# An autoencoder kernel on one core: the last chunks' logits in two alternating sets of PSUM banks, the weights loaded from ScalarE's queue, and x and y moved two chunks at a time

## Chip, cores and metric

The kernel runs on one core of one Trainium2 chip. The metric is the device time of one execution in microseconds (us). Everything is float32.

## What is computed

```python
# r_x: (1024, 10202) float32, w: (10202, 32), b: (32,)
h = jax.nn.sigmoid(x @ w + b)
y_pred = jax.nn.sigmoid(h @ w.T)
```

The input x and the output y have 41.8 MB each, w has 1.3 MB, and the hidden layer is only 32 wide. So 85 MB are moved in all.

## The kernel before, in words

**Tiles, chunks and rounds.** The 1024 rows are eight tiles of 128 rows. A tile's 10202 columns are five chunks of 2048 columns (the fifth has 2010). A chunk is four rounds of four 128x128 blocks. `x_sb` and `y_sb` hold two tiles each, as ten slots of one chunk (8192 bytes a partition and slot).

**The encoder.** For each round TensorE transposes four blocks of x into one of three PSUM banks (`turn`, L312), VectorE copies that bank to `turned` (L241, the last round L244 and L245), and TensorE multiplies the copy with `w_sb` and accumulates into `sum_ps` (`add`, L320). After a tile's last round VectorE copies the four partial sums out (`copy_quarters`, L251), TensorE adds them up (`add_quarters`, L327), and ScalarE takes the sigmoid with the bias into `h_sb` (`hidden`, L195).

**The decoder.** For each chunk TensorE makes four matmuls of 512 columns into the four banks of `logit_ps` (`decode`, L338). ScalarE turns them into y with two activations of 1024 columns a partition (`probs`, L181), and between the two it issues the store of the chunk before (`store`, L170). All eight PSUM banks are in use: three for turning, one for the sums, four for the logits.

**Order.** TensorE's order is written out by hand: in the step of chunk c of tile t it turns that chunk, adds the chunk before, and decodes a chunk that lies some five steps back (`LATE` = 2: a tile's last two chunks are decoded in the first two steps of the tile after the next). When x is used up, seven decodes are left (chunks 3 and 4 of tile 6 and all of tile 7). Each of them waits until ScalarE has emptied `logit_ps` (`pe.wait_ge(probs_ready, ...)`).

**Queues.** SyncE (SP) issues the four loads of w, 256 KB each into 32 partitions (L132), then the ten loads of the first two tiles of x (L123), and from there one chunk's load of tile t+2 each time TensorE has turned that chunk of tile t. ScalarE (ACT) issues the bias (L208), the last rows of w (`w_end_loads`, L211), and the stores. VectorE's first instruction is `w_rows(0)` (L260): it waits for all four loads of w and transposes a third of it; the copies of the turned blocks are queued behind it. `w_raw`, where w lands, is the space of the last two slots of `y_sb`.

Of the kernel before, what the change touches and what calls it, by code (L numbers as in the profile page):

```python
# [5 lines left out]
def rec_autoencoder(nc: bass.Bass, x: bass.AP, w: bass.AP, b: bass.AP, y: bass.AP):  # L6
# [35 lines left out]
    x_tiles = x.rearrange("(t p) v -> t p v", p=P)  # L42
    y_tiles = y.rearrange("(t p) v -> t p v", p=P)

    def chunk_cols(c):
        return slice(c * CHUNK, min(V, (c + 1) * CHUNK))

    ctx = ExitStack()
    with ctx:
        def sb(name, shape, dt=f32):  # L50
# [25 lines left out]
        turn_ps = [pb(f"turn_ps{i}", [P, BANK]) for i in range(TURN_BANKS)]  # L76
        sum_ps = pb("sum_ps", [P, BANK])
        logit_ps = pb("logit_ps", [P, G * BANK])

        w_padded = sem("w_padded")  # L80
# [37 lines left out]
        @block.sync  # L118
        def _(sp):
            def load(t, parity, c):  # L120
                cols = chunk_cols(c)
                slot = parity * CHUNKS + c
                sp.dma_start(x_sb[:, slot, 0:cols.stop - cols.start],  # L123
                             x_tiles[t, :, cols]).then_inc(x_loaded[slot], 16)

            def tile_step(t, parity):
                for c in range(CHUNKS):
                    sp.wait_ge(round_turned, ROUNDS * t + (c + 1) * CHUNK_ROUNDS)
                    load(t + 2, parity, c)

            for to, rows in w_loads:
                sp.dma_start(to, rows).then_inc(w_loaded, 16)  # L132
            for t in range(2):
                for c in range(CHUNKS):
# [4 lines left out]
            for slot in range(2 * CHUNKS):  # L139
                sp.wait_ge(stored[slot], 16 * TILES // 2)  # L140

        @block.gpsimd
        def _(pool):
# [20 lines left out]
        @block.scalar  # L164
        def _(act):
            def store(t, parity, c):
                cols = chunk_cols(c)
                slot = parity * CHUNKS + c
                act.wait_ge(probs_ready, EVACS * (CHUNKS * t + c + 1))
                act.dma_start(y_tiles[t, :, cols],  # L170
                              y_sb[:, slot, 0:cols.stop - cols.start]).then_inc(stored[slot], 16)

            def probs(t, parity, c, uses):
                slot = parity * CHUNKS + c
                if uses is not None:
                    act.wait_ge(stored[slot], 16 * uses)
                act.wait_ge(logits_ready, CHUNKS * t + c + 1)  # L177
                cols = y_sb[:, slot, :].rearrange("p (k g j) -> p g k j", g=G, j=D)
                for e in range(EVACS):
                    per = G // EVACS  # L180
                    nc.scalar.activation(  # L181
                        cols[:, e * per:(e + 1) * per, :, :],
                        logit_ps[:, e * per * BANK:(e + 1) * per * BANK].rearrange(
                            "p (g k j) -> p g k j", g=per, j=D),
                        ACT.Sigmoid).then_inc(probs_ready, 1)
# [12 lines left out]
            def tile_step(t, parity, late_uses, uses):  # L198
                for c in range(CHUNKS):
                    if c == 1:  # L200
                        hidden(t - 1, 1 - parity)
                    if c < LATE:
                        probs(t - 2, parity, CHUNKS - LATE + c, late_uses)
                    else:
                        probs(t - 1, 1 - parity, c - LATE, uses)

            for g in range(G):
                act.dma_start(bias[g * D:(g + 1) * D, 0:1], b.rearrange("(d o) -> d o", o=1)).then_inc(bias_loaded, 16)  # L208
            act.wait_ge(w_padded, 1)
            for to, rows in w_end_loads:  # L210
                act.dma_start(to, rows).then_inc(w_end_loaded, 16)  # L211
            act.wait_ge(consts_ready, 1)
            nc.scalar.activation(warm[0:1, 0:1], ident[0:1, 0:1], ACT.Sigmoid)  # L213
            act.wait_ge(bias_loaded, 16 * G)
            hidden(0, 0)
            for c in range(CHUNKS - LATE):
                probs(0, 0, c, None)
            tile_step(2, 0, None, None)
            tile_step(3, 1, None, 1)
            with act.Fori(0, (TILES - 4) // 2) as i:  # L220
                tile_step(2 * i + 4, 0, i + 1, i + 1)
                tile_step(2 * i + 5, 1, i + 1, i + 2)
            last = (TILES - 1) % 2
            probs(TILES - 2, 1 - last, CHUNKS - LATE, TILES // 2 - 1)
            hidden(TILES - 1, last)
            for c in range(CHUNKS - LATE + 1, CHUNKS):
                probs(TILES - 2, 1 - last, c, TILES // 2 - 1)
            for c in range(CHUNKS):
                probs(TILES - 1, last, c, TILES // 2 - 1)
            store(TILES - 1, last, CHUNKS - 1)  # L230

        @block.vector
# [64 lines left out]
        def _(pe):  # L297
            def turn(t, parity, use, c, started):

                slot = parity * CHUNKS + c  # L300
                pe.wait_ge(x_loaded[slot], 16 * use)
# [28 lines left out]
            def decode(t, parity, c, first):  # L330
                if c == 0:
                    pe.wait_ge(h_ready, t + 1)
                if not first:
                    pe.wait_ge(probs_ready, EVACS * (CHUNKS * t + c))
                for g in range(G):
                    at = slice(g * D, (g + 1) * D)
                    cols = w_cols[at, c * CHUNK_BLOCKS:(c + 1) * CHUNK_BLOCKS, :].rearrange("d k j -> d (k j)")
                    ins = nc.tensor.matmul(logit_ps[:, g * BANK:(g + 1) * BANK], h_sb[at, parity, :], cols,  # L338
                                           start=True, stop=True)
                ins.then_inc(logits_ready, 1)  # L340

# [69 lines left out]
```

## Time and profile before

| | |
|---|---|
| Median of three runs | 215.66 us (215.18 to 215.93) |
| Profiled execution, its own time | 215.16 us |
| Its span in the trace | 213.3 us |
| TensorE busy | 175.3 us, 82% of the span |
| VectorE, ScalarE busy | 113.2 us, 81.9 us |
| Moved by DMA | 85.06 MB, 399 GB/s over the span |
| The two large queues' share of the 16 DMA engines | 49.7% and 47.5% |

The span is the time from the first to the last instruction in the trace; 1.9 us of the execution lie around it. Queue q1 is SyncE's, q10 ScalarE's. A load or store of one chunk is one transfer of 1 MB; the DMA engines carry it as packets, one for each partition's row, and end it with small packets that tell of the landing.

### The profile page before, as it was taken

How to read it: one execution, taken by the hardware profiler on the slowest of the kernel's cores; microseconds unless marked ns; L12 is line 12 of the kernel's file. 1: busy time of each engine (PE TensorE's matmuls, PEld its weight loads, DVE VectorE, ACT ScalarE, POOL GpSimd, SP SyncE). 2: the span in 40 equal slices, each digit the busy share in tenths (PEclk: the TensorE clock that was granted, in tenths of full speed). 3: DMA queues.
4: the chain of work that ended last, by engine and by line, in shares of the span. 5: the costliest groups of instructions: out<-in, count | busy, mean ns of one | idle time of the engine just before them, and what ended most of it. 6: DMA issues, size and time to landing. Idle time of an engine off the chain costs nothing.

```text
span 213.3 us, 5610 instructions
## 1 busy us (share of the span) xinstructions
PE 175.3 (82%) x2256; PEld 118.3 (55%) x2256; DVE 113.2 (53%) x182; ACT 81.9 (38%) x90; POOL 3.0 (1%) x12
## 2 busy tenths in 40 slices
PE   0059877899999999999999999999999998356430
PEld 0057666657676776676676677767766764010000
DVE  0339899966764675467556746664665562000000
ACT  0200000035543553454355435444545453743450
POOL 5000000000000000000000000000000000000000
PEclk9999999999999999999999999999999999755555
DMA  6999999999999999999999999999999999999567
GB/s 149 274 365 424 421 419 420 424 414 422 426 425 424 420 424 427 419 425 419 432 422 430 422 425 429 422 433 419 433 422 430 420 415 416 418 416 383 227 287 308
DMA packets 12170, 85.06 MB, mean 399 GB/s; under 512 B 1599, under 2 KB 1599, under 8 KB 3966
## 3 DMA queue, kind: packets, MB, share of 16 engines
q1 hardware_dynamic: 6080, 42.84, 49.7%
q10 hardware_dynamic: 6078, 42.05, 47.5%
q8 instruction: 9, 0.15, 0.3%
q14 instruction: 3, 0.02, 0.0%
HBM read 43.09 MB, written 41.79 MB: 398 GB/s over the span
## 4 chain that ended last, share of the span: by engine, by line
PE 75%; issue 6%; ACT 5%; DMA 5%; DVE 5%; SPq 1%; ACTq 0%; DVEq 0%
PE turn_ps L312 34%; PE logit_ps L338 23%; PE sum_ps L320 17%; ACT y_sb L181 5%; DMA x_sb<-in_r_x_dram 5%; DVE turned L241 4%; SPq L132 1%; DVE w_sb L260 1%; PE sum_ps L327 1%; DVE w_cols L266 0%; ACTq L170 0%; DVE turned L245 0%; DVEq L239 0%; ACTq L177 0%; ACTq L220 0%
## 5 line engine op out<-in xcount | busy, mean ns | idle before, releaser
L241 DVE COPY turned<-turn_ps 128x512 f32<-128x512 f32 x152 | 94.6, 683 | 54.9 <-PE turn_ps L312 54.8
L181 ACT ACTIVATE y_sb<-logit_ps 128x1024 f32<-128x1024 f32 x80 | 77.6, 1022 | 87.4 <-PE logit_ps L338 87.4
L312 PE MATMUL turn_ps<-ident,x_sb 128*128 128x128 f32 (+1 forms) x640 | 86.8, 283 | 16.8 <-DMA x_sb<-in_r_x_dram 13.0
L312 PEld LDWEIGHTS turn_ps<-ident,x_sb 128*128 128x128 f32 (+1 forms) x640 | 70.0, 143 | 46.4 <-issue 35.1
L338 PE MATMUL logit_ps<-w_cols,h_sb 32*128 32x512 f32 x320 | 50.9, 708 | 13.4 <-ACT y_sb L181 13.4
L320 PE MATMUL sum_ps<-turned,w_sb 128*32 128x128 f32 (+1 forms) x1280 | 43.3, 276 | 0.5 <-ACT h_sb L195 0.5
L320 PEld LDWEIGHTS sum_ps<-turned,w_sb 128*32 128x32 f32 (+1 forms) x1280 | 32.5, 109 | 11.5 <-ACT h_sb L195 5.3
L338 PEld LDWEIGHTS logit_ps<-w_cols,h_sb 32*128 32x128 f32 x320 | 13.5, 198 | 27.5 <-ACT y_sb L181 18.0
L195 ACT ACTIVATE h_sb<-sum_ps,bias 128x128 f32<-128x128 f32 x8 | 2.9, 368 | 32.8 <-PE sum_ps L327 32.8
L260 DVE STREAM_TRANSPOSE w_sb<-y_sb 128x1024 f32<-128x1024 f32 x3 | 6.1, 2048 | 9.0 <-DMA y_sb<-in_L_rec_w_dram 9.0
L266 DVE STREAM_TRANSPOSE w_cols<-y_sb 128x1024 f32<-128x1024 f32 x3 | 5.9, 1973 | 0.0
L244 DVE COPY turned<-turn_ps 128x384 f32<-128x384 f32 x8 | 4.4, 550 | 0.0
L213 ACT ACT_TABLE_LOAD x1 | 1.3, 1283 | 5.9 <-issue 5.9
L251 DVE COPY quarters<-sum_ps 128x128 f32<-128x128 f32 x8 | 2.3, 292 | 2.3 <-PE sum_ps L320 2.0
L327 PE MATMUL sum_ps<-quarters,same_d 128*128 128x128 f32 x16 | 3.2, 281 | 0.0
L327 PEld LDWEIGHTS sum_ps<-quarters,same_d 128*128 128x128 f32 x16 | 2.4, 191 | 0.8 <-issue 0.8
L245 DVE COPY turned<-turn_ps 90x128 f32<-90x128 f32 x8 | 2.2, 278 | 0.0
L158 POOL TENSOR_SCALAR_AFFINE_SELECT same_d<-same_d 128x128 f32<-128x128 f32 x4 | 1.2, 308 | 0.6
L151 POOL MEMSET y_sb<- 128x1024 f32 x1 | 1.0, 951 | 0.3 <-POOLq L400 0.3
L153 POOL TENSOR_SCALAR_AFFINE_SELECT ident<-ident 128x128 f32<-128x128 f32 x1 | 0.3, 292 | 0.2 <-POOL ident L152 0.2
L213 ACT ACTIVATE warm<-ident 1x1 f32<-1x1 f32 x1 | 0.2, 202 | 0.0
L155 POOL MEMSET same_d<- 128x128 f32 x1 | 0.2, 204 | 0.1
(5 smaller groups left out, 0.6 us busy)
## 6 DMA issues: line engine op xcount, KB each, us to landing
x_sb<-in_r_x_dram SPq DMA_DIRECT2D x32, 1024.0 KB, 21.8
out_dram<-y_sb ACTq DMA_DIRECT2D x32, 1024.0 KB, 17.4
x_sb<-in_r_x_dram SPq DMA_DIRECT2D x8, 1005.0 KB, 24.1
out_dram<-y_sb ACTq DMA_DIRECT2D x8, 1005.0 KB, 17.2
y_sb<-in_L_rec_w_dram SPq DMA_DIRECT2D x4, 256.0 KB, 5.0
y_sb<-in_L_rec_w_dram ACTq DMA_DIRECT2D x4, 60.0 KB
bias<-in_L_rec_b_dram ACTq DMA_DIRECT2D x4, 0.1 KB, 4.7
y_sb<-in_L_rec_w_dram ACTq DMA_DIRECT2D x2, 4.0 KB
```

Of the source, the lines that this page charges most:

```text
L181: nc.scalar.activation(cols[:, e * per:(e + 1) * per, :, :], logit_ps[:, e * per * BANK:(e + 1) * per * BANK].rearrange("p (g k j) -> p g ...
L195: nc.scalar.activation(h_sb[:, parity, :], sum_ps[:, P:2 * P], ACT.Sigmoid, bias=bias[:, 0:1]).then_inc(h_ready, 1)
L241: nc.vector.tensor_copy(turned[:, slot, :], bank[:, :]).then_inc(round_copied, 1)
L244: nc.vector.tensor_copy(turned[:, slot, 0:whole], bank[:, 0:whole])
L245: nc.vector.tensor_copy(turned[0:LAST, slot, whole:], bank[0:LAST, whole:]).then_inc(round_copied, 1)
L251: nc.vector.tensor_copy(quarters[:, :], sum_ps[:, 0:P]).then_inc(quarters_copied, 1)
L260: nc.vector.transpose(w_sb[:, blocks, :].rearrange("p i d -> p d i"), w_raw[:, m, :, :].rearrange("p j d -> p d j")).then_inc(w_rows_ready, 1)
L266: nc.vector.transpose(w_cols[:, blocks, :].rearrange("p i j -> p j i"), w_raw[:, m, :, :]).then_inc(w_cols_ready, 1)
L312: ins = nc.tensor.transpose(bank[0:n, j * P:(j + 1) * P], x_sb[:, slot, at:at + n], ident[:, :])
L320: ins = nc.tensor.matmul(sum_ps[j * D:(j + 1) * D, 0:P], w_sb[0:n, ROUND * r + j, :], turned[0:n, (parity * ROUNDS + r) % TURNED, j * P:(j ...
L327: nc.tensor.matmul(sum_ps[:, P:2 * P], same_d[:, :], quarters[:, :], start=True, stop=True).then_inc(sum_ready, 1)
L338: ins = nc.tensor.matmul(logit_ps[:, g * BANK:(g + 1) * BANK], h_sb[at, parity, :], cols, start=True, stop=True)
```

## The change

There are three edits.

1. **Logits of the last seven decodes.** `turn_ps` and `sum_ps` become parts of one tensor of four banks, `work_ps`. When nothing is left to turn or sum, the decodes alternate between `logit_ps` and `work_ps`, and each waits for the evacuation of the decode two before it instead of the last one (`behind` = 1).
2. **Weights.** The four loads of w move from the head of SyncE's queue to the head of ScalarE's, and the bias goes behind all of w.
3. **Transfers.** Chunks 0 and 1, and chunks 2 and 3, of a tile are loaded by one transfer, and stored by one: 16384 contiguous bytes a partition in place of 8192. Chunk 4 still goes alone. The load of a pair waits until both chunks have been turned, TensorE waits for the pair before it turns its first chunk, and the store of a pair is issued in the `probs` of the chunk behind it.

```diff
             def load(t, parity, c):
-                cols = chunk_cols(c)
+
+                cols = slice(c * CHUNK, min(V, (c + 2) * CHUNK))
                 slot = parity * CHUNKS + c
-                sp.dma_start(x_sb[:, slot, 0:cols.stop - cols.start],
-                             x_tiles[t, :, cols]).then_inc(x_loaded[slot], 16)
+                to = x_sb[:, slot:parity * CHUNKS + min(CHUNKS, c + 2), :].rearrange("p a b -> p (a b)")
+                sp.dma_start(to[:, 0:cols.stop - cols.start], x_tiles[t, :, cols]).then_inc(x_loaded[slot], 16)
 
             def tile_step(t, parity):
-                for c in range(CHUNKS):
-                    sp.wait_ge(round_turned, ROUNDS * t + (c + 1) * CHUNK_ROUNDS)
+                for c in range(0, CHUNKS, 2):
+                    sp.wait_ge(round_turned, ROUNDS * t + min(CHUNKS, c + 2) * CHUNK_ROUNDS)
                     load(t + 2, parity, c)
 
-            for to, rows in w_loads:
-                sp.dma_start(to, rows).then_inc(w_loaded, 16)
...
             def store(t, parity, c):
-                cols = chunk_cols(c)
+
+                if c % 2 or c == CHUNKS - 1:
+                    first = c - c % 2
+                    cols = slice(first * CHUNK, min(V, (c + 1) * CHUNK))
+                    slot = parity * CHUNKS + first
+                    act.wait_ge(probs_ready, EVACS * (CHUNKS * t + c + 1))
+                    out = y_sb[:, slot:parity * CHUNKS + c + 1, :].rearrange("p a b -> p (a b)")
+                    act.dma_start(y_tiles[t, :, cols], out[:, 0:cols.stop - cols.start]).then_inc(stored[slot], 16)
...
-            for g in range(G):
-                act.dma_start(bias[g * D:(g + 1) * D, 0:1], b.rearrange("(d o) -> d o", o=1)).then_inc(bias_loaded, 16)
+            for to, rows in w_loads:
+                act.dma_start(to, rows).then_inc(w_loaded, 16)
             act.wait_ge(w_padded, 1)
             for to, rows in w_end_loads:
                 act.dma_start(to, rows).then_inc(w_end_loaded, 16)
+            for g in range(G):
+                act.dma_start(bias[g * D:(g + 1) * D, 0:1], b.rearrange("(d o) -> d o", o=1)).then_inc(bias_loaded, 16)
...
             last = (TILES - 1) % 2
-            probs(TILES - 2, 1 - last, CHUNKS - LATE, TILES // 2 - 1)
             hidden(TILES - 1, last)
-            for c in range(CHUNKS - LATE + 1, CHUNKS):
-                probs(TILES - 2, 1 - last, c, TILES // 2 - 1)
+            probs(TILES - 2, 1 - last, CHUNKS - 2, TILES // 2 - 1)
+            probs(TILES - 2, 1 - last, CHUNKS - 1, TILES // 2 - 1, work_ps)
             for c in range(CHUNKS):
-                probs(TILES - 1, last, c, TILES // 2 - 1)
+                probs(TILES - 1, last, c, TILES // 2 - 1, work_ps if c % 2 else logit_ps)
             store(TILES - 1, last, CHUNKS - 1)
...
             add(TILES - 1, last, CHUNKS - 1)
-            decode(TILES - 2, 1 - last, CHUNKS - LATE, False)
+            decode(TILES - 2, 1 - last, CHUNKS - 2, False)
             add_quarters(TILES - 1)
-            decode(TILES - 2, 1 - last, CHUNKS - LATE + 1, False)
+
+            pe.wait_ge(round_copied, ROUNDS * TILES)
+            pe.wait_ge(h_ready, TILES)
+            decode(TILES - 2, 1 - last, CHUNKS - 1, True, work_ps)
             for c in range(CHUNKS):
-                decode(TILES - 1, last, c, False)
+                decode(TILES - 1, last, c, False, work_ps if c % 2 else logit_ps, 1)
```

How the instructions stand at the two ends of the program: first the head of ScalarE's program (L170 and L173 are stores), before:

```order
L208 DMA bias<-in_L_rec_b_dram 32x1 x4
L211 DMA y_sb<-in_L_rec_w_dram 15x1024 x4
L211 DMA y_sb<-in_L_rec_w_dram 1x1024 x2
L211 DMA y_sb<-in_L_rec_w_dram 1x832
L213 ACT_TABLE_LOAD
```

and of the change:

```order
L210 DMA y_sb<-in_L_rec_w_dram 32x2x1024 x4
L213 DMA y_sb<-in_L_rec_w_dram 15x1024 x4
L213 DMA y_sb<-in_L_rec_w_dram 1x1024 x2
L213 DMA y_sb<-in_L_rec_w_dram 1x832
L215 DMA bias<-in_L_rec_b_dram 32x1 x4
L217 ACT_TABLE_LOAD
```

The loads of w now stand on the queue that ScalarE issues on, ahead of the bias, while SyncE's queue begins with the first pair of x.

The end of ScalarE's program, tile 6's chunk 3 to tile 7's last chunk, before:

```order
L195 ACTIVATE h_sb<-sum_ps,bias 128x128
L181 ACTIVATE y_sb<-logit_ps 128x2x16x32
L170 DMA out_dram<-y_sb 128x2048
L181 ACTIVATE y_sb<-logit_ps 128x2x16x32 x2
L170 DMA out_dram<-y_sb 128x2010
L181 ACTIVATE y_sb<-logit_ps 128x2x16x32 x2
L170 DMA out_dram<-y_sb 128x2048
L181 ACTIVATE y_sb<-logit_ps 128x2x16x32 x2
L170 DMA out_dram<-y_sb 128x2048
```

and of the change (from the same `hidden`; its last store, of chunk 4, follows):

```order
L197 ACTIVATE h_sb<-work_ps,bias 128x128
L183 ACTIVATE y_sb<-logit_ps 128x2x16x32 x2
L183 ACTIVATE y_sb<-work_ps 128x2x16x32
L173 DMA out_dram<-y_sb 128x4096
L183 ACTIVATE y_sb<-work_ps 128x2x16x32
L183 ACTIVATE y_sb<-logit_ps 128x2x16x32
L173 DMA out_dram<-y_sb 128x2010
L183 ACTIVATE y_sb<-logit_ps 128x2x16x32
L183 ACTIVATE y_sb<-work_ps 128x2x16x32 x2
L183 ACTIVATE y_sb<-logit_ps 128x2x16x32
L173 DMA out_dram<-y_sb 128x4096
```

The hidden layer now comes ahead of tile 6's chunk 3, the activations read the two sets in turn, and stores of 4096 columns stand at every second chunk.

## Rows read from the trace of the kernel before

**Rows 1.** The page: 40 slices, busy tenths, clock and GB/s.
```profile
PE   0059877899999999999999999999999998356430
PEclk9999999999999999999999999999999999755555
GB/s 149 274 365 424 421 419 420 424 414 422 426 425 424 420 424 427 419 425 419 432 422 430 422 425 429 422 433 419 433 422 430 420 415 416 418 416 383 227 287 308
```

**Rows 2.** Last load of x, issued 134.14: size, us to landing.
```profile
x_sb<-in_r_x_dram SPq DMA_DIRECT2D x1, 1005.0 KB, 33.9
```

**Rows 3.** Timeline: second store, last chunk turned, tile 6's chunk 3, last hidden layer.
```profile
52.35 0.37 ACTq L170 DMA_DIRECT2D out_dram<-y_sb  x1
...
173.77 2.10 PE L312 MATMUL turn_ps<-ident,x_sb 128*128 128x128 f32 x16
...
180.01 1.14 PE L338 MATMUL logit_ps<-w_cols,h_sb 32*128 32x512 f32 x8 [1.04 <-ACT y_sb L181]
181.08 0.49 PE L327 MATMUL sum_ps<-quarters,same_d 128*128 128x128 f32 x2
...
183.10 0.37 ACT L195 ACTIVATE h_sb<-sum_ps,bias 128x128 f32<-128x128 f32 x1
```

**Rows 4.** Waits: engine, for whom, us in total, times, longest.
```profile
PE turn_ps L312 <- DMA x_sb<-in_r_x_dram: 13.0, 1, 13.0
```

**Rows 5.** Timeline of the tail, one decode and evacuation: start us, us, work.
```profile
195.52 2.09 PE L338 MATMUL logit_ps<-w_cols,h_sb 32*128 32x512 f32 x8 [2.12 <-ACT y_sb L181]
197.73 1.02 ACT L181 ACTIVATE y_sb<-logit_ps 128x1024 f32<-128x1024 f32 x1 [2.27 <-PE logit_ps L338]
197.76 0.34 ACTq L170 DMA_DIRECT2D out_dram<-y_sb  x1
198.65 1.02 ACT L181 ACTIVATE y_sb<-logit_ps 128x1024 f32<-128x1024 f32 x1
...
199.72 2.09 PE L338 MATMUL logit_ps<-w_cols,h_sb 32*128 32x512 f32 x8 [2.12 <-ACT y_sb L181]
...
208.12 0.34 ACTq L170 DMA_DIRECT2D out_dram<-y_sb  x1
```

**Rows 6.** Windows of the tail: us, busy of each engine, clock, DMA share, GB/s.
```profile
196.00:198.00 2.00, 1.61 (x8) 0.03 (x4) 0.00 (x0) 0.27 (x1) 0.00 (x0) 0.50 0.69 282
...
200.00:202.00 2.00, 1.81 (x8) 0.24 (x8) 0.00 (x0) 0.06 (x1) 0.00 (x0) 0.50 0.54 217
...
209.00:210.00 1.00, 0.00 (x0) 0.00 (x0) 0.00 (x0) 0.00 (x0) 0.00 (x0) 0.50 1.05 438
```

**Rows 7.** Stores issued at 193.55, 197.76, 201.97, 206.17, 208.12: size, us to landing.
```profile
out_dram<-y_sb ACTq DMA_DIRECT2D x1, 1024.0 KB, 9.2
...
out_dram<-y_sb ACTq DMA_DIRECT2D x1, 1024.0 KB, 7.5
...
out_dram<-y_sb ACTq DMA_DIRECT2D x1, 1024.0 KB, 5.9
...
out_dram<-y_sb ACTq DMA_DIRECT2D x1, 1024.0 KB, 4.2
...
out_dram<-y_sb ACTq DMA_DIRECT2D x1, 1005.0 KB, 4.8
```

**Rows 8.** Queues, 2 to 5 us: packets, MB, share of 16 engines' time.
```profile
q1 hardware_dynamic: 195, 0.66, 89.1%
q10 hardware_dynamic: 115, 0.00, 3.0%
```

**Rows 9.** Queues, 140 to 150 us.
```profile
q1 hardware_dynamic: 294, 2.13, 50.5%
q10 hardware_dynamic: 293, 2.11, 50.2%
```

**Rows 10.** Timeline of the start: start us, us, work.
```profile
8.95 2.00 DVE L260 STREAM_TRANSPOSE w_sb<-y_sb 128x1024 f32<-128x1024 f32 x1 [8.95 <-DMA y_sb<-in_L_rec_w_dram]
...
13.04 5.66 PE L312 MATMUL turn_ps<-ident,x_sb 128*128 128x128 f32 x32 [13.04 <-DMA x_sb<-in_r_x_dram]
14.17 0.69 DVE L241 COPY turned<-turn_ps 128x512 f32<-128x512 f32 x1 [3.21 <-PE turn_ps L312]
```

**Rows 11.** The page, issues: size, median us from issue to landing.
```profile
y_sb<-in_L_rec_w_dram SPq DMA_DIRECT2D x4, 256.0 KB, 5.0
...
bias<-in_L_rec_b_dram ACTq DMA_DIRECT2D x4, 0.1 KB, 4.7
```

**Rows 12.** Queues, 6 to 12 us.
```profile
q1 hardware_dynamic: 223, 1.44, 87.5%
```

More of the change, by code:

```diff
@@ L43, in rec_autoencoder @@
     y_tiles = y.rearrange("(t p) v -> t p v", p=P)
-    def chunk_cols(c):
-        return slice(c * CHUNK, min(V, (c + 1) * CHUNK))
     ctx = ExitStack()
@@ L74, in rec_autoencoder @@
             "p (m j d) -> p m j d", j=D, d=D)
-        turn_ps = [pb(f"turn_ps{i}", [P, BANK]) for i in range(TURN_BANKS)]
-        sum_ps = pb("sum_ps", [P, BANK])
+        work_ps = pb("work_ps", [P, (TURN_BANKS + 1) * BANK])
+        turn_ps = [work_ps[:, i * BANK:(i + 1) * BANK] for i in range(TURN_BANKS)]
+        sum_ps = work_ps[:, TURN_BANKS * BANK:]
         logit_ps = pb("logit_ps", [P, G * BANK])
@@ L120, in load @@
             def load(t, parity, c):
-                cols = chunk_cols(c)
+                cols = slice(c * CHUNK, min(V, (c + 2) * CHUNK))
                 slot = parity * CHUNKS + c
-                sp.dma_start(x_sb[:, slot, 0:cols.stop - cols.start],
-                             x_tiles[t, :, cols]).then_inc(x_loaded[slot], 16)
+                to = x_sb[:, slot:parity * CHUNKS + min(CHUNKS, c + 2), :].rearrange("p a b -> p (a b)")
+                sp.dma_start(to[:, 0:cols.stop - cols.start], x_tiles[t, :, cols]).then_inc(x_loaded[slot], 16)
             def tile_step(t, parity):
-                for c in range(CHUNKS):
-                    sp.wait_ge(round_turned, ROUNDS * t + (c + 1) * CHUNK_ROUNDS)
+                for c in range(0, CHUNKS, 2):
+                    sp.wait_ge(round_turned, ROUNDS * t + min(CHUNKS, c + 2) * CHUNK_ROUNDS)
                     load(t + 2, parity, c)
-            for to, rows in w_loads:
-                sp.dma_start(to, rows).then_inc(w_loaded, 16)
             for t in range(2):
-                for c in range(CHUNKS):
+                for c in range(0, CHUNKS, 2):
                     load(t, t, c)
@@ L138, in _ @@
                     tile_step(2 * i + e, e)
-            for slot in range(2 * CHUNKS):
-                sp.wait_ge(stored[slot], 16 * TILES // 2)
+            for parity in range(2):
+                for c in range(0, CHUNKS, 2):
+                    sp.wait_ge(stored[parity * CHUNKS + c], 16 * TILES // 2)
         @block.gpsimd
@@ L166, in store, with probs @@
             def store(t, parity, c):
-                cols = chunk_cols(c)
-                slot = parity * CHUNKS + c
[L169 to L175, printed above, removed]
+                if c % 2 or c == CHUNKS - 1:
[5 more added lines that the diff above has]
+                    act.dma_start(y_tiles[t, :, cols], out[:, 0:cols.stop - cols.start]).then_inc(stored[slot], 16)
+            def probs(t, parity, c, uses, logits=logit_ps):
+                slot = parity * CHUNKS + c
+                if uses is not None and c % 2 == 0:
                     act.wait_ge(stored[slot], 16 * uses)
@@ L182, in probs @@
                         cols[:, e * per:(e + 1) * per, :, :],
-                        logit_ps[:, e * per * BANK:(e + 1) * per * BANK].rearrange(
+                        logits[:, e * per * BANK:(e + 1) * per * BANK].rearrange(
                             "p (g k j) -> p g k j", g=per, j=D),
@@ L300, in turn @@
                 slot = parity * CHUNKS + c
-                pe.wait_ge(x_loaded[slot], 16 * use)
+                if c % 2 == 0:
+                    pe.wait_ge(x_loaded[slot], 16 * use)
                 for r in range(c * CHUNK_ROUNDS, (c + 1) * CHUNK_ROUNDS):
@@ L328, in add_quarters, with decode @@
                                  start=True, stop=True).then_inc(sum_ready, 1)
-            def decode(t, parity, c, first):
+            def decode(t, parity, c, first, logits=logit_ps, behind=0):
                 if c == 0:
@@ L333, in decode @@
                 if not first:
-                    pe.wait_ge(probs_ready, EVACS * (CHUNKS * t + c))
+                    pe.wait_ge(probs_ready, EVACS * (CHUNKS * t + c - behind))
                 for g in range(G):
@@ L337, in decode @@
                     cols = w_cols[at, c * CHUNK_BLOCKS:(c + 1) * CHUNK_BLOCKS, :].rearrange("d k j -> d (k j)")
-                    ins = nc.tensor.matmul(logit_ps[:, g * BANK:(g + 1) * BANK], h_sb[at, parity, :], cols,
+                    ins = nc.tensor.matmul(logits[:, g * BANK:(g + 1) * BANK], h_sb[at, parity, :], cols,
                                            start=True, stop=True)
```

## The prediction

> **What bounds the kernel now.** Read the page first. TensorE is busy from slice 3 to the tail, so one is tempted to call it the bound; but the GB/s row stands at 414 to 433 for thirty-three slices, falls only in the last three, and is low in the first three [rows 1]. Both are at work at once: TensorE sets when a chunk is ready, DMA when it is gone. The last load of x shows how far they are apart: issued at 134.1, landed 33.9 us later, at 168.0 [rows 2], and TensorE turned it at 173.8 [rows 3], so the queues are full and TensorE still has what it needs; its only wait for x in the whole run is the first, 13.0 us [rows 4].
>
> The tail looks bound by the chain decode, evacuate, decode: 2.1 us of matmuls at half clock (1.2 GHz, to which it fell when the turning ended [rows 1]), then two activations 0.92 us apart, and only then the next decode, 4.2 us a chunk [rows 5]. The DMA share there is 0.54 to 0.69 [rows 6], which seems to say that the stores wait for ScalarE. But that share is a mean over 16 engines, and a transfer has landed only when the last of them is done. Add the time to landing to each issue: 202.8, 205.3, 207.9, 210.4, 212.9 [rows 7]. The issues are 4.2 us apart, the landings 2.5. A queue that drains at 2.5 us a megabyte while work comes every 4.2 us is working off a backlog, and it reaches its end just as the last store comes. A store that finds little ahead of it lands in 4.2 us, the one issued at 193.55 took 9.2: so at least one DMA engine lags some 5 us behind the rest and is busy to the very end, although the mean falls. Whatever ends the kernel earlier must make this engine's work shorter, not only ScalarE's.
>
> **Two bounds for the sum.** The new end is the later of two: the slowest DMA engine's work, and the production of the last stores. The base is the last landing, 212.9; the span is 0.4 more, the execution another 1.9, and the median of the runs lies 0.5 above the profiled execution (215.66 against 215.16).
>
> **The DMA engine's work.** Pairing removes packets: of the 80 transfers of x and y, 64 become 32, each engine carries 8 rows of a transfer, so 512 data packets of 8192 B become 256 of 16384, and 32 packets that tell of a landing go. A packet's fixed price can be had in two ways. Tiny ones (bias, landings) took 3.0% of 48 us for 115, which is 12.5 ns each [rows 8]. And in the steady stretch an engine carried 2.13 MB in 50.5% of 160 us, 26.4 GB/s, or 310 ns for 8192 B [rows 9], against 299 ns at the highest rate any window shows, 438 GB/s over 16 engines [rows 6]: 11 ns. I take 256 x 11 ns = 2.8 us; the bounds are 0 (the rows are still cut at 8192 B, or the price is not one of packets) and 288 x 12.5 ns = 3.6 us. The Trainium skill (DMA: Bandwidth & Descriptors, Why small descriptors are slow) names a fixed overhead of about 3 cycles a packet; at that page's 850 MHz it is 3.5 ns, and the estimate by it would be 0.9 us instead of 2.8.
>
> The start: the engines are 92% busy from 2 to 5 us, but carry w at 15.4 GB/s each, 266 ns for a row of 4096 B [rows 8], since each load fills 32 partitions. Mixed with x these rows may go faster: between 0 and 16 rows x (266 - 149) ns = 1.9 us. The engines are full, so I take 0.5. The slowest engine is then done at 212.9 - 2.8 - 0.5 = 209.6.
>
> **Weights behind pairs of x.** This is the term that looks harmless. VectorE's first instruction needs all of w; w landed at 8.95, the transpose took 2.00, x came at 13.04 and the first copy ran at 14.17 [rows 10]. All copies are queued behind that transpose, and TensorE can turn three rounds without them, no more. Now both queues begin together. Each engine has 16 rows of w (256 rows of 4096 B over 16), and how the queues share an engine decides. With both full they carry 294 and 293 packets in 10 us [rows 9]; and the bias, 0.1 KB, took 4.7 us to land beside w's 5.0 [rows 11], so a tiny packet waits its turn behind a large one: the turns go by packet, not by byte. So each row of w waits for one packet of x, now 16384 B and 620 ns: 16 x (620 + 266) = 14.2 us. If those packets are as slow as x was from 6 to 12 us, 1.44 MB in 84 us or 17.1 GB/s, they take 958 ns [rows 12]: 19.6 us. That stretch held the narrow loads of w's last rows, so I stay a quarter of the way up, 15.5, from about 2 us: w lands at 17.5 (16.2 to 21.6). The first pair of x is there by 11 or so and no longer decides. The first copy is at 19.5 instead of 14.2; since three banks are already turned, copies then follow each other at once, which returns 0.4 us. Everything on TensorE moves about 5.0 us later (3.7 to 9.1), since from there on it has no wait in which to make it up. The Trainium skill speaks against this edit (same page, Queues, rings and completion order): an engine goes round robin over its queues and changes only at a packet's boundary. By that rule the shift would be the 5.0 above, where sharing by byte would give none; the equal counts of packets agree with it, and no row has queues with packets of 4096 and 16384 B.
>
> Behind this shift, the queues could run dry once: the loads wait for pairs to be turned, and the first store now holds chunks 0 and 1, so it goes where the second went, at 52.35 [rows 3], and 5 us later, near 57. Until then only loads run. TensorE passes a chunk in 4.2 us and its load takes 2.5, so the backlog of the first ten loads melts; a gap of 0 to 3 us near 50 us is possible. The slowest engine, which lags, feels least of it. I put 0; at 3 us the DMA bound would be 212.6.
>
> **The tail.** Hidden now comes first: the sum's matmul ends at 181.6 [rows 3], the sigmoid takes 0.37, so chunk 3's activations run from 182.0 and chunk 4's begin at 184.0. Then the two sets overlap, and a chunk costs the longer of 2.1 us of matmuls at half clock and 1.9 of ScalarE, about 2.1: tile 7's last activation ends at 196.4 instead of 208.1. Production is faster by 11.7 us, and almost none of it counts. What counts is that tile 6's chunks 2 and 3 are now one store, issued at 184.0 where chunk 2 went at 181.3. With the shift that is 189.0. A lone store of 1 MB lands 4.2 us after its issue [rows 7], 2.5 of which are its data, so 1.7 of start and finish; then eight chunks follow without a gap at 2.5 - 0.06: 189.0 + 1.7 + 19.5 = 210.2. This is later than 209.6 and decides: span 210.6, execution 212.5, in terms of the median 213.0. I predict 212.9.
>
> **Rivals.**
> First, w comes early or the engines gain more. If the turns went by byte, a row of w would wait 155 ns: 16 x (266 + 155) = 6.7 us, w at 8.7; then x decides, the shift is near 0, production ends at 205 to 206, and only the DMA work counts, 209.6 down to 207.4 with both upper bounds: 210 to 212.2. Against it stands the bias's 4.7 us. Chance 0.21.
> Second, the pairs do nothing: rows are still carried as 8192 B, or the price sits in bytes. Then w waits 16 x (310 + 266) = 9.2 us, the shift is about -0.5, and the slowest engine ends at 212.9 less 0 to 0.9: 214.8 to 215.7. For it: no row shows a 16384 B packet of x or y. Chance 0.17, most of it within 0.3%.
> Third, on the other side: the weights come so late that the kernel is slower. Each microsecond of shift costs one at the end once production decides; at the slow price of [rows 12] the shift is 9.1, and the last landing 184.0 + 9.1 + 1.7 + 19.5 = 214.3, that is 217.1. It decides from a shift of 8.3, w at 20.8. For it: 17.1 GB/s is what x really got beside w. Against it: only while w's narrow rows crowd a few partitions. Chance 0.11.
> My forecast, a shift of 3 to 7 with packets of 16384 B, 211 to 215, has 0.51.
>
> **How the numbers follow.** A measurement of this kernel tells about 0.3%, 0.65 us. Faster: 0.51 + 0.21 + 0.04 of the second = 0.76. Within 0.3%: 0.13. Slower: 0.11. The range leaves out half of the third rival and the best tenth of the first: 209.8 to 215.9.
>
> **What the new profile would show.** The first STREAM_TRANSPOSE of VectorE released by w near 17.5 instead of 8.95, and the first copy near 19.5. TensorE's last turned chunk near 178.8. In the tail, decodes 2.1 us apart and logits alternating; the last store issued near 201. 256 fewer data packets an engine (some 4100 in all), and a GB/s row some 1% higher. The last landings still 2.5 us a megabyte apart. If the copies start by 15, the term for w is wrong; if the GB/s row stays at 422, the packet's price is; if the last landings come apart, the lag of one engine was not the bound.

## The result and the profile after

The change makes the kernel slower: 220.41 us (219.71 to 220.83, 4 runs) against 215.56 us before (215.18 to 215.93, 4 runs), a ratio of 1.0222 with a 95% interval of 1.0188 to 1.0256. The profiled execution took 220.19 us, 218.4 of them the span. The forecast was 212.9 us, with a range of 209.8 to 215.9 and a chance of 0.11 for slower.

The page of the changed kernel, 40 slices of 5.46 us:

```profile
PE   0050787789999999999999999999999999764000
...
GB/s 206 317 336 279 355 424 417 429 423 319 339 336 396 360 429 420 427 430 428 417 428 438 428 429 429 421 436 432 426 425 434 423 431 421 407 396 426 420 393 50
```

Against [rows 1] two things are new. The rate is low for the first five slices instead of three, and there is a hole from the tenth slice to the fourteenth (49 to 76 us), where the kernel before ran at 420 to 426. The end, in turn, is full almost to the last slice. VectorE, as the next lines show, waits 20.5 us for w where it waited 9.0.

The start, as a timeline (start us, us, work):

```profile
11.79 2.79 PE L316 MATMUL work_ps<-ident,x_sb 128*128 128x128 f32 x12 [11.79 <-DMA x_sb<-in_r_x_dram]
...
20.52 2.02 DVE L263 STREAM_TRANSPOSE w_sb<-y_sb 128x1024 f32<-128x1024 f32 x1 [20.52 <-DMA y_sb<-in_L_rec_w_dram]
...
22.44 2.54 DVE L244 COPY turned<-work_ps 128x512 f32<-128x512 f32 x4
...
23.14 3.80 PE L316 MATMUL work_ps<-ident,x_sb 128*128 128x128 f32 x20 [8.56 <-DVE turned L244]
...
181.88 2.10 PE L316 MATMUL work_ps<-ident,x_sb 128*128 128x128 f32 x16
```

x was there at 11.8, TensorE turned three rounds and stood still for 8.6 us. The first copy came at 22.4 instead of 14.2 [rows 10], which is 8.3 us later, and the last chunk was turned at 181.9 instead of 173.8 [rows 3]: 8.1 us of the shift are still there 160 us later.

The tail (same columns) and the last two stores' size and time to landing, issued at 201.10 and 202.93:

```profile
197.45 1.14 PE L343 MATMUL work_ps<-w_cols,h_sb 32*128 32x512 f32 x8 [0.69 <-ACT y_sb L183]
199.01 2.06 ACT L183 ACTIVATE y_sb<-work_ps 128x1024 f32<-128x1024 f32 x2
...
out_dram<-y_sb ACTq DMA_DIRECT2D x1, 2048.0 KB, 14.4
...
out_dram<-y_sb ACTq DMA_DIRECT2D x1, 1005.0 KB, 15.0
```

A decode comes every 1.83 us, paced by ScalarE's two activations. The eight matmuls take 1.14 us, since the granted clock is still at 2.4 GHz here; in the kernel before it had fallen to 1.2 GHz and they took 2.09 [rows 5]. Production ends at 203, in spite of the shift five microseconds earlier than before. And yet the last stores wait 14 to 15 us for their landing. So the end is DMA's, and what has to be explained is why DMA ended 5 us later, at 217.9 instead of 212.9, with the same bytes to move.

### The profile page after: what moved, and what is told of

It is laid out like the page before. It is cut to its first block, busy times and chain, and to the rows that moved or that the text cites. A ratio compares the mean times of both kernels' runs of the same rounds, so it can differ in the third digit from the quotient of the medians.

```text
span 218.4 us, 5509 instructions
## 1 busy us (share of the span) xinstructions
PE 170.9 (78%) x2256; PEld 118.1 (54%) x2256; DVE 113.0 (52%) x182; ACT 81.3 (37%) x90; POOL 3.0 (1%) x12
## 4 chain that ended last, share of the span: by engine, by line
PE 68%; DMA 8%; ACT 5%; issue 5%; DVE 5%; ACTq 1%; DVEq 0%
PE work_ps L316 34%; PE work_ps L324 17%; PE logit_ps L343 17%; DMA y_sb<-in_L_rec_w_dram 8%; ACT y_sb L183 5%; DVE turned L244 3%; DVE w_sb L263 2%; PE work_ps L331 1%; ACTq L210 1%; DVE w_cols L269 0%; ACTq L173 0%; ACT h_sb L197 0%; DVE turned L248 0%; DVEq L242 0%; ACTq L224 0%
## 5 line engine op out<-in xcount | busy, mean ns | idle before, releaser
L244 DVE COPY turned<-work_ps 128x512 f32<-128x512 f32 x152 | 94.5, 681 | 51.6 <-PE work_ps L316 51.6
L316 PE MATMUL work_ps<-ident,x_sb 128*128 128x128 f32 (+1 forms) x640 | 87.7, 285 | 24.0 <-DVE turned L244 12.2
L316 PEld LDWEIGHTS work_ps<-ident,x_sb 128*128 128x128 f32 (+1 forms) x640 | 70.9, 144 | 53.6 <-issue 33.9
L183 ACT ACTIVATE y_sb<-logit_ps 128x1024 f32<-128x1024 f32 x74 | 72.0, 1030 | 73.2 <-PE logit_ps L343 73.2
L343 PE MATMUL logit_ps<-w_cols,h_sb 32*128 32x512 f32 x296 | 42.2, 639 | 3.1 <-ACT y_sb L183 3.1
L324 PE MATMUL work_ps<-turned,w_sb 128*32 128x128 f32 (+1 forms) x1280 | 43.3, 276 | 0.5 <-ACT h_sb L197 0.5
L324 PEld LDWEIGHTS work_ps<-turned,w_sb 128*32 128x32 f32 (+1 forms) x1280 | 32.5, 109 | 11.5 <-ACT h_sb L197 5.3
L263 DVE STREAM_TRANSPOSE w_sb<-y_sb 128x1024 f32<-128x1024 f32 x3 | 6.1, 2048 | 20.5 <-DMA y_sb<-in_L_rec_w_dram 20.5
L183 ACT ACTIVATE y_sb<-work_ps 128x1024 f32<-128x1024 f32 x6 | 6.0, 1094 | 0.0
L343 PE MATMUL work_ps<-w_cols,h_sb 32*128 32x512 f32 x24 | 3.4, 638 | 1.8 <-ACT y_sb L183 1.3
L247 DVE COPY turned<-work_ps 128x384 f32<-128x384 f32 x8 | 4.4, 546 | 0.0
## 6 DMA issues: line engine op xcount, KB each, us to landing
x_sb<-in_r_x_dram SPq DMA_DIRECT2D x16, 2048.0 KB, 18.2
out_dram<-y_sb ACTq DMA_DIRECT2D x8, 1005.0 KB, 19.7
```

The source lines that it names most:

```text
L183: nc.scalar.activation(cols[:, e * per:(e + 1) * per, :, :], logits[:, e * per * BANK:(e + 1) * per * BANK].rearrange("p (g k j) -> p g k ...
L244: nc.vector.tensor_copy(turned[:, slot, :], bank[:, :]).then_inc(round_copied, 1)
L247: nc.vector.tensor_copy(turned[:, slot, 0:whole], bank[:, 0:whole])
L263: nc.vector.transpose(w_sb[:, blocks, :].rearrange("p i d -> p d i"), w_raw[:, m, :, :].rearrange("p j d -> p d j")).then_inc(w_rows_ready, 1)
L316: ins = nc.tensor.transpose(bank[0:n, j * P:(j + 1) * P], x_sb[:, slot, at:at + n], ident[:, :])
L324: ins = nc.tensor.matmul(sum_ps[j * D:(j + 1) * D, 0:P], w_sb[0:n, ROUND * r + j, :], turned[0:n, (parity * ROUNDS + r) % TURNED, j * P:(j ...
```

## The experiments

Each kernel was timed beside the kernel before on the same chip. Ratios are to the kernel before, with their 95% interval. They come from three chips, on which the kernel before had medians of 215.6 to 215.8 us (215.56 beside the change), so a difference between the medians of two kernels below is good to some 0.3 us.

| Kernel | pairs | w | sets in the tail | median us | ratio |
|---|---|---|---|---|---|
| `tail_only` | none | SyncE | two | 215.66 | 0.9994 (0.9981 to 1.0007) |
| `w_only` | none | ScalarE | one | 218.91 | 1.0134 (1.0088 to 1.0180) |
| `pairs_only` | x and y | SyncE | one | 219.39 | 1.0167 (1.0139 to 1.0194) |
| `all_but_w` | x and y | SyncE | two | 214.75 | 0.9953 (0.9926 to 0.9979) |
| `w_and_tail` | none | ScalarE | two | 218.71 | 1.0126 (1.0093 to 1.0159) |
| `shift_only` | x and y | SyncE, copies held back | two | 219.06 | 1.0156 (1.0139 to 1.0173) |
| `w_alone_first` | x and y | ScalarE, x waits | two | 215.19 | 0.9968 (0.9946 to 0.9989) |
| `x_pairs_w_tail` | x | ScalarE | two | 222.82 | 1.0341 (1.0323 to 1.0360) |
| `y_pairs_w_tail` | y | ScalarE | two | 221.17 | 1.0277 (1.0237 to 1.0317) |
| `x_single_start` | all but the first | SyncE | two | 213.67 | 0.9917 (0.9897 to 0.9938) |
| `w_split` | x and y | both | two | 214.37 | 0.9950 (0.9926 to 0.9975) |
| `split_single` | all but the first | both | two | 213.38 | 0.9887 (0.9871 to 0.9904) |

### The three edits apart

Theory A was: w waits behind large packets of x, this shifts all compute, and the shift makes DMA run dry near 50 us. Theory B: the pairs do that by themselves. The edits are those of the change, each taken from its diff, alone or left out.

`all_but_w` puts the four loads back, and with them the bias, which is again at the head of ScalarE's queue:

```diff
+            for to, rows in w_loads:
+                sp.dma_start(to, rows).then_inc(w_loaded, 16)
             for t in range(2):
                 for c in range(0, CHUNKS, 2):
                     load(t, t, c)
```

> The change with the weights' edit undone: the four loads of w are again at the head of SyncE's queue, ahead of the first pair of x. Theory A (the turns of the two queues: a row of w waits for a packet of 16384 B) has w landed near 9 instead of 20.5 us and VectorE's first copy near 17 instead of 22.4, the gap in the GB/s row around 50 to 75 us nearly closed, and a time of 212.5 to 214.5 us, faster than the kernel before. Theory B (the pairs make the gap by themselves: loads wait for two chunks, the first store comes a chunk late) has w landed near 9 too, but the gap still there and a time of 217 us or more.

w landed at 8.4, the copies began at 16.8, and the time was 214.75 us, 0.25 above theory A's range. The weights' edit is therefore worth 5.7 us beside the other two (220.41 against 214.75), and is what turns a small gain into a loss. Theory B is out as the main cause, though a small hole is left (below).

`w_only` is the kernel before with edit 2 alone.

> The kernel before with the weights' edit alone, so w shares the engines with x in packets of 8192 B. Theory A: w lands at 16 x (about 400 for a packet of x + 200 for a row of w) from 2 us, 11.5 to 13 us, the first copy at 13.5 to 15, and the time is within 1 us of before. Theory B: the same, since there are no pairs. If w lands at 18 or later, it is not the size of x's packets that makes it late but the queue.

Both theories missed this one: w landed at 15.8 even with x in packets of 8192 B, and the kernel lost 3.2 us. Its last store is issued at 212.48 instead of 208.12 [rows 5], and it lands 4.4 us later, where it was 4.8, so in this tail the shift goes straight to the end. With the alternating sets, as `w_and_tail`, the loss is nearly the same, 3.1 us, but it is then DMA's (below). Why w was so late is taken up below.

`pairs_only` is edit 3 alone.

> The kernel before with the pairs alone, for x and y. Theory A: x's first pair lands near 15.4, so all starts 2.4 us late; packets cost 7 ns less each, 1.8 us; the engine that lags decides the end: 213 to 215.5 us. Theory B: a gap of several us at 50 to 75 us, 217 us or more.

219.39 us: theory A's time missed by 3.9, and theory B's time was met, but not by its hole, for the rate was 416 GB/s from 50 to 65 us and 411 from 65 to 80. The first pair shifts all by 2.8 us, and in the old tail, 4.2 us a chunk, the last pair can go only when its second chunk is done. DMA stands still for it, and then has 2 MB ahead of the very last store. A window before that pair is issued (us, busy of PE, PEld, DVE, ACT and POOL, clock, DMA share, GB/s), and size and us to landing of the last two stores, issued at 207.46 and 209.41:

```profile
205.00:207.00 2.00, 1.78 (x8) 0.52 (x8) 0.00 (x0) 0.17 (x1) 0.00 (x0) 0.50 0.00 0
...
out_dram<-y_sb ACTq DMA_DIRECT2D x1, 2048.0 KB, 6.3
...
out_dram<-y_sb ACTq DMA_DIRECT2D x1, 1005.0 KB, 6.8
```

209.41 + 6.8 = 216.2, where before it was 208.12 + 4.8 = 212.9 [rows 7]. With the alternating sets the same pairs take 214.75: the edit of the tail, worth nothing alone, is worth 4.6 us beside the pairs.

`tail_only` is edit 1 alone.

> The kernel before with the alternating sets alone. As in the prediction, the slowest DMA engine is busy to the end, so both theories have the last store issued near 196 instead of 208, its landing 16 us later, and the time within 0.7 us of before. If the decode chain was the bound instead, it is 5 us faster or more.

215.66 us, a ratio of 0.9994: nothing. The last store was issued at 195.24, 12.9 us earlier than before, and landed 18.2 us later. Its windows (columns as in the last fence) show what it waits for:

```profile
196.00:198.00 2.00, 0.00 (x0) 0.00 (x0) 0.00 (x0) 0.00 (x0) 0.00 (x0) 0.50 1.02 422
...
209.00:210.00 1.00, 0.00 (x0) 0.00 (x0) 0.00 (x0) 0.00 (x0) 0.00 (x0) 0.50 0.06 25
...
out_dram<-y_sb ACTq DMA_DIRECT2D x1, 1005.0 KB, 18.2
```

A share of 0.06 is one engine of sixteen, and it moves 25 GB/s, about what an engine carried in the steady stretch: the others are done, and a single DMA engine works off what is left, almost to the end of the span at 213.9. This is the lag that the prediction read out of the landings, seen directly. The changed kernel ends the same way, with 0.06 and 24 GB/s at 215 us.

### Why w is late: the queues take turns by packet

`w_alone_first` is the change with one wait more:

```diff
+            sp.wait_ge(w_loaded, 16 * len(w_loads))
             for t in range(2):
                 for c in range(0, CHUNKS, 2):
                     load(t, t, c)
```

> The change, with one wait more: SyncE issues its first load of x only when w has landed. w stays on ScalarE's queue. If it is the sharing of the engines that makes w late (theory A), w lands near 8.5 us and the first pair of x near 16, all later work starts 2.5 to 3.5 us later than in the kernel before instead of 8, the hole in the GB/s row around 50 to 75 us nearly closes, and the time is 214.5 to 216.5 us. If ScalarE's queue itself is slow for w (rival), w lands after 12 and the time stays above 218.

w landed at 7.7 from the same queue of ScalarE, the first pair at 15.4, and the time was 215.19 us, within theory A's range. So it is not the queue that is slow, but sharing the engines. How they share is to be read in the changed kernel's queues (packets, MB, share of 16 engines' time), first 2 to 5 us, then 6 to 12:

```profile
q1 hardware_dynamic: 35, 0.57, 60.3%
...
q10 hardware_dynamic: 36, 0.15, 14.3%
...
q1 hardware_dynamic: 112, 1.57, 81.7%
q10 hardware_dynamic: 115, 0.34, 18.1%
```

35 packets against 36 and 112 against 115, but 0.57 MB against 0.15 and 1.57 against 0.34: equal numbers, unequal bytes. The Trainium skill (DMA: Bandwidth & Descriptors, Queues, rings and completion order) has an engine go round its queues and change only at a packet's end. The equal counts agree with it. A packet of x takes 831 ns (0.57 MB in 60.3% of 48 us is 19.7 GB/s), a row of w some 190. 16 rows of w at 831 + 190 ns are 16.3 us, from 2 us on 18.3. The rest up to 20.5 would fit the small packets taking turns of their own: of the 112 and 115, 96 are rows of x and 83 rows of w (by their sizes), so 16 and 32 are small ones. No run tried it alone.

`w_only` fits the same count. Its queues moved 160 packets each from 6 to 12 us, 1.16 MB of x in 70.2% of the engines' time and 0.53 MB of w in 32.1%. So a packet of x of 8192 B takes 476 ns and a row of w 238 (small packets counted in), where 400 and 200 had been expected. 16 turns are 11.4 us, w at 13.4; with four turns more, one for each load's landing, it is 15.3, and 15.8 was measured. So halving x's packets brings w in 4.7 us earlier, but not to where it lands without sharing.

The next two show the same turns in the steady stretch. `x_pairs_w_tail` and `y_pairs_w_tail` are the change with one side's transfers put back to single chunks, as in the `-` lines of its diff for `store` and for `load`.

> The change without the pairs of y: each chunk of y is stored alone, one chunk earlier for even chunks, x goes in pairs, w from ScalarE's queue. The start is that of the change: w near 20.5 us, the copies at 22.4. Theory A (the cost comes from the hole around 50 to 75 us): the first store goes 4 us earlier, the hole shrinks by 2 us or more, and the time is 217 to 219 us although the stores' packets are again of 8192 B. Rival (the cost is made in the first 27 us, by mixed packets): 220 us or more.

> The change without the pairs of x: x is loaded chunk by chunk in rows of 8192 B, y is stored in pairs, w from ScalarE's queue. w lands near 15.8 us as in the run of the weights' edit alone, the copies start at 17.7, a shift of 4. Theory A: a hole of 1 to 3 us is left since the first store is late, and the time is 215.5 to 218 us. Rival (pairs of y cost in themselves, in the steady stretch): 219 us or more.

Both are slower than the change, 222.82 and 221.17 us, and theory A's expectation of both failed. The rival for `y_pairs_w_tail`, a cost in the steady stretch, held. The rival for `x_pairs_w_tail` had the time right but not the place: its first 27 us are those of the change (296 GB/s against 297). Where only y is paired, a store's packet is twice as long as a load's, and the loads get the smaller part. The pages' issues of `y_pairs_w_tail` (size, median us to landing), its waits of TensorE for x, and a window:

```profile
x_sb<-in_r_x_dram SPq DMA_DIRECT2D x32, 1024.0 KB, 22.4
out_dram<-y_sb ACTq DMA_DIRECT2D x16, 2048.0 KB, 11.6
...
PE work_ps L315 <- DMA x_sb<-in_r_x_dram: 16.4, 5, 8.5
...
186.00:190.00 4.00, 4.00 (x60) 2.71 (x62) 2.55 (x5) 0.01 (x1) 0.00 (x0) 1.00 0.04 14
```

In 140 to 150 us the stores moved 2.53 MB and the loads 1.85, where the kernel before had 2.11 and 2.13 [rows 9]. TensorE, which never waited for x after the start [rows 4], now waits for it four times more, 7.9 us in all beside the first 8.5: 1.3, 3.4 and 1.4 us between 148 and 163 us, and 1.8 at 184. The last load, issued at 138.0, took 47.7 us to land. There is no hole near 50 us (425 GB/s from 50 to 65); it has moved to 180 to 190 us (256 GB/s from 180 to 186, then 14), where the stores have caught up, only the last load is left, which lands at 185.7, and then DMA has almost nothing to do.

Where only x is paired it is the stores that fall behind (median time to landing 20.5 us for 1 MB, against 12.4 for the 2 MB of x). The hole is there although the first store is issued at 56.9 instead of 60.4, with 309 and 431 GB/s from 50 to 65 and 65 to 80 us against 324 and 387 in the change. At 425 GB/s that is 3.9 us lacking instead of 4.9, so the late first store makes 1.0 us of the hole. The rest goes with the shift and with loads that may be issued only when a pair has been turned: with single loads and a shift of 4 us there is no hole (`w_and_tail`, below), and none with pairs and a shift of less than 1 us (`x_single_start`, below). No run has single loads at a shift of 8, so how much is due to each is open. Nor is it settled why `x_pairs_w_tail` ends 2.4 us after the change: one engine alone is at work for its last 5 us, and for nearly 4 in the change.

### What the lateness costs: the start and the hole

Two costs were possible: less is moved in the first 27 us, or DMA runs dry later. Each was made alone. `shift_only` is `all_but_w` with VectorE kept busy:

```diff
             w_rows(0)
+            for i in range(6):
+                nc.vector.transpose(y_sb[:, i, 0:D * D].rearrange("p (i j) -> p j i", j=D), w_raw[:, 0, :, :])
             for r in range(ROUNDS):
```

> The change with w back at the head of SyncE's queue, so the transfers start as in that kernel (214.75 us), but VectorE makes six transposes of 128x1024 of no use before its first copy: the copies start near 22.4 us as in the change, a shift of 5.6. Theory A (the shift makes DMA run out of work near 50 us): a hole near 50 to 65 us as in the change, and 217.5 to 219.5 us. Theory S (the cost is made in the first 27 us, where w and x share the engines): 215 to 216 us.

`w_and_tail` is the change without its pairs.

> The kernel before with the weights' edit and the alternating sets, without pairs. The tail's decodes no longer wait, so the shift of 4 us costs nothing by itself, and without pairs DMA does not run out of work; what is left is what the first 27 us lose by w and x sharing the engines: 0.86 MB less moved by then, 2 us. Theory S: 217 to 218.5 us. Theory A alone: 215.3 to 216.3 us.

Both costs are real: `shift_only` took 219.06 us, within theory A's range, and `w_and_tail` 218.71, 0.2 above theory S's. The windows of four kernels (columns as above): 0 to 27, 50 to 65 and 65 to 80 us of the change,

```profile
0.00:27.00 27.00, 6.66 (x37) 6.12 (x41) 6.14 (x8) 1.49 (x2) 3.02 (x12) 1.00 0.95 297
50.00:65.00 15.00, 14.99 (x212) 10.02 (x213) 10.58 (x17) 6.17 (x7) 0.00 (x0) 1.00 0.88 324
65.00:80.00 15.00, 15.00 (x216) 10.79 (x214) 9.61 (x16) 7.78 (x9) 0.00 (x0) 1.00 0.99 387
```

of `all_but_w`,

```profile
0.00:27.00 27.00, 10.15 (x113) 9.16 (x114) 11.60 (x14) 1.49 (x2) 3.02 (x12) 1.00 0.93 327
50.00:65.00 15.00, 14.98 (x190) 10.18 (x188) 10.07 (x16) 8.13 (x9) 0.00 (x0) 1.00 1.00 406
65.00:80.00 15.00, 15.00 (x215) 10.04 (x213) 9.69 (x18) 5.82 (x6) 0.00 (x0) 1.00 1.00 416
```

of `shift_only`,

```profile
0.00:27.00 27.00, 8.16 (x67) 7.42 (x68) 17.92 (x16) 1.49 (x2) 3.02 (x12) 1.00 0.93 328
50.00:65.00 15.00, 14.97 (x190) 9.99 (x183) 10.48 (x17) 7.41 (x8) 0.00 (x0) 1.00 0.85 303
65.00:80.00 15.00, 15.00 (x214) 10.10 (x212) 9.04 (x16) 6.54 (x8) 0.00 (x0) 1.00 1.00 405
```

of `w_and_tail`, with the first 27 us of `tail_only` behind it:

```profile
0.00:27.00 27.00, 10.28 (x77) 9.06 (x77) 9.84 (x12) 1.49 (x2) 3.04 (x12) 1.00 0.95 285
50.00:65.00 15.00, 14.98 (x203) 10.00 (x206) 11.26 (x18) 7.19 (x9) 0.00 (x0) 1.00 1.01 423
...
0.00:27.00 27.00, 12.94 (x149) 11.68 (x152) 13.58 (x18) 1.49 (x2) 3.02 (x12) 1.00 0.94 326
```

and three stretches within the hole of the change:

```profile
53.00:54.50 1.50, 1.50 (x28) 1.18 (x30) 1.50 (x4) 1.07 (x2) 0.00 (x0) 1.00 0.20 76
54.50:55.00 0.50, 0.50 (x24) 0.33 (x13) 0.50 (x2) 0.00 (x0) 0.00 (x0) 1.00 0.00 0
...
60.00:65.00 5.00, 4.99 (x64) 3.33 (x61) 2.78 (x5) 2.29 (x3) 0.00 (x0) 1.00 1.00 329
```

Turn the missing rate into time at 425 GB/s. `shift_only` moves as much as `all_but_w` in 27 us (328, 327) and lacks 15 x 103/425 + 15 x 11/425 = 4.0 us in the hole; it is 219.06 - 214.75 = 4.3 us slower. `w_and_tail` has no hole (423) and lacks 27 x 41/425 = 2.6 us at the start; against `tail_only` it is 218.71 - 215.66 = 3.1 us slower. The change lacks 27 x 30/425 = 1.9 us at the start and 15 x 82/425 + 15 x 29/425 = 3.9 in the hole against `all_but_w`, 5.8 in all; it is 5.7 us slower. The account closes. The single costs add up to more, 7.4. Two reasons can be argued and were not tried: `w_and_tail` loses more at the start (2.6) than the change (1.9), and a queue that has moved less by 27 us has more left when the hole comes. `shift_only` had its first copy at 20.92, not at 22.4 as meant, so its shift is 4.2 us beside `all_but_w` and the change's 5.7.

Note the column of the share. At 0 to 27 us it is 0.95 in the change, higher than in `all_but_w` (0.93), while 9% less is moved: packets of x and w on one engine in turns are each slow, and a slow packet counts as busy.

The same column splits the hole. Against 425 GB/s all through, the change lacks 4.9 us in it (15 x 101/425 + 15 x 38/425). By its shares of 0.88 and 0.99, about 1.9 us of them are engines without work: the pair of x issued at 45.95 is done by 54.5, the next is issued only at 54.26, and from 54.5 to 55.0 no engine moves anything. The other 3.0 us are engines that are busy but slow, as from 60 to 65 us, a share of 1.00 at 329 GB/s. Why packets are slow there is open.

### Versions that beat both

`x_single_start` is `all_but_w` with tile 0's first two chunks loaded apart (TensorE then waits for each of them), `w_split` is `all_but_w` with w on both queues and the bias behind it, and `split_single`, whose loads are shown, is both edits:

```diff
+            for c in range(2):
+                sp.dma_start(x_sb[:, c, :], x_tiles[0, :, c * CHUNK:(c + 1) * CHUNK]).then_inc(x_loaded[c], 16)
             for t in range(2):
-                for c in range(0, CHUNKS, 2):
+                for c in range(2 - 2 * t, CHUNKS, 2):
                     load(t, t, c)
...
-            for to, rows in w_loads:
+            for to, rows in w_loads[:2]:
                 sp.dma_start(to, rows).then_inc(w_loaded, 16)
...
+            for to, rows in w_loads[2:]:
+                act.dma_start(to, rows).then_inc(w_loaded, 16)
```

> The change with w back at the head of SyncE's queue, and tile 0's chunks 0 and 1 loaded one by one. The first chunk lands near 13, the copies start near 14.2 as in the kernel before, 2.6 us ahead of the same kernel with a first pair. Theory A (the loss comes through the shift, as DMA runs out of work near 50 us): what is left of the hole closes and the time is 213.0 to 214.3 us. Rival (the lagging DMA engine alone decides): within 0.4 us of the 214.75 us of the kernel with a first pair.

> The change with w's four loads at the head of both queues, two on SyncE's and two on ScalarE's, ahead of x and of the bias. The two that fill partitions 0 to 63 go on one queue, the two for 64 to 127 on the other. If a load of w is slow because it fills few partitions, two at a time go faster: w lands near 6.5 us instead of 8.4, x's first pair near 13.5 to 14.5, and the time is 0.5 to 1.5 us below the 214.75 us of the kernel with w on SyncE's queue alone. If w's loads only share one rate, no difference.

> As the last, and tile 0's chunks 0 and 1 loaded one by one. If both gains are there and add up: 212.3 to 213.2 us, against 213.67 us with the single chunks alone.

With the first chunk alone the copies start at 14.5, the hole is gone (426 GB/s from 50 to 65 us), and the time is 213.67 us, 1.1 below `all_but_w`: theory A's reading, while the rival had expected no more than 0.4. So with almost no shift the pairs leave no hole. Splitting w brings it in at 7.2 instead of 8.4, but 0.4 us in time, less than expected (0.5 to 1.5) and within the spread of the runs. Both together give 213.38 us, 1.1% below the kernel before, the best that was run, though 0.2 us above what was expected of it.

## Why the prediction was wrong, step by step

**What bounds the kernel: right.** One lagging DMA engine busy to the end was read from landings 2.5 us apart, and `tail_only` shows it: almost 13 us of earlier production are worth nothing, and a single engine is at work at last. (A slip in the reading: the rate falls in the last four slices, not the last three [rows 1].)

**The weights: the right term, too small.** The weights behind packets of x were named as the harmful term, and w was put at 17.5 us (16.2 to 21.6). It landed at 20.5. The turns by packet hold. Mis-sized was the packet of x beside w: 620 ns taken, with a quarter of the way to 958; measured 831. The turns of small packets had no term. The shift was 8.1 us, not 5.0, and within its bounds of 3.7 to 9.1.

**The step that failed: "I put 0" for the queues running dry.** The prediction saw the gap near 50 us, gave it 0 to 3 us, and dropped it because the slowest engine lags and would feel least of it. The hole cost 4.9 us in the change, and the slowest engine was not spared: the share falls from 53 us on, and is 0.00 from 54.5 to 55.0, so this engine too had run out. Its backlog was by then some 1.5 us, less than the hole. What DMA lacked was work that had not been issued, and beyond that some 3.0 us went to slow packets, for which the prediction had no term. It also blamed the late first store, which made 1.0 us of it.

**A second step: the start, 0.5 us gained.** Against the kernel before (328 GB/s in the first 27 us) the change loses 27 x 31/425 = 2.0 us there. Mixing w with x is the cause: 1.9 us against `all_but_w`, 2.6 without pairs. The rows of w did go faster, some 190 ns instead of 266, but a packet of x took 831 instead of 620. "The engines are full, so I take 0.5" was the fault: engines as full as before moved 9 to 13% less.

**Packets: the right sign, mis-sized.** 2.8 us were taken. The kernel with all pairs but the first and w on SyncE's queue is 215.66 - 213.67 = 2.0 us faster than `tail_only`, and neither has a hole. In the steady stretch of the change, 140 to 150 us, an engine carries

```profile
q10 hardware_dynamic: 159, 2.34, 55.0%
q1 hardware_dynamic: 162, 2.00, 47.0%
```

4.34 MB in 163.2 us, 26.6 GB/s where it was 26.4 [rows 9]. Over 85 MB this would be 1.5 us, so 2.0 is what the pairs are worth as a whole, and not shown to be all in the packets. The estimate of 0.9 us by the Trainium skill (DMA: Bandwidth & Descriptors, Why small descriptors are slow) was 1.1 us too low; the 2.8 were 0.8 too high.

**The tail: which bound decides was wrong.** The prediction let production decide, 210.2 against 209.6: the store issued at 189.0 would find nothing ahead of it, and eight chunks would follow. That store was issued at 191.9 and its 2 MB took 11.2 us to land, where 1.7 + 5.0 had been reckoned. DMA was some 4.5 us behind when it came, and decided with 15 us to spare. The last landings are 2.5 us a megabyte apart, as forecast. Where the last store was issued, 202.9 against "near 201", is close by two errors that partly cancel: the shift was 3 us larger, and the decodes came 1.83 us apart instead of 2.1, as the clock did not fall.

**The sum in the prediction's terms, as measured**: the last landing before, 212.9, + 2.0 for the start, + 4.9 for the hole, - 2.0 for the packets, is 217.8; measured 202.93 + 15.0 = 217.9. Each term is read from one execution at 425 GB/s, so this is an estimate; by it the DMA bound had the right form, and three of its terms had the wrong size, the hole above all. The third rival had the right side and the right culprit, w, but its mechanism, production moved past the end, is not what happened: it set the point of decision at a shift of 8.3 us and 217.1 us at a shift of 9.1, and the kernel took 220.4 at 8.1.

## What to carry to other kernels

Where two queues share the DMA engines in turns of one packet, the packet's length is the share: a small load that something waits for must not stand opposite a stream of longer packets, and load and store should have rows of the same length, as the two kernels with one side paired suggest. In a kernel that is bound by bytes, a late start of compute need not be hidden by slack further on; ask at which moment the issued work runs out if everything that issues it comes so much later, and charge the whole gap, for a lagging engine does not bridge more than its own lag. And before shortening a tail, compare the landings: if they come closer together than the issues, a lagging engine owns the end.

## What the runs showed of the hardware

- A mean DMA share hides the slowest engine: at the end of `tail_only` one engine of sixteen works alone for about 4 us, at 24 GB/s.
- A share near 1 does not mean full rate: from 60 to 65 us of the change it is 1.00 at 329 GB/s.
- x and w in turns on the same engines moved 285 to 297 GB/s in the first 27 us at a share of 0.95, while w alone and then x moved 326 to 328 at 0.93 to 0.94.
- In the change's tail, with 0.69 us idle between decodes of 1.14 us, the granted clock was 2.4 GHz; in the tail before, with 2.1 us idle between decodes of 2.09, it was 1.2 GHz [rows 5].
- Why one engine lags is open. It is alone at the end for about 2 us in `y_pairs_w_tail` and about 5 in `x_pairs_w_tail`.
